# A graph layer on one core: the aggregation as a loop over ten groups, and expert rows stored for each choice

## The chip, the core and the metric

The kernel runs on one core of a Trainium2 chip (trn2). The metric is the device time of one execution in microseconds (us). The engines are TensorE (PE, with its weight loads PEld), VectorE (DVE), ScalarE (ACT), GpSimd (POOL, which issues the indirect DMAs) and SyncE (SP, which issues the plain DMAs). Each works through its own instructions in order and waits on semaphores that the others or the DMA engines raise.

## What is computed

N = 3125 nodes of C = 256 features, E = 53125 edges sorted by destination, 16 experts, two of them chosen for each node.

```python
xn = layernorm(x)
# graph part: the kernel projects first, y = xn @ W.T, then gathers rows of y
agg[n] = sum over edges e with src[e] == n of edge_weight[e] * xn[dst[e]]
x1 = x + agg @ W.T + b + linear_attention_block(xn)     # attention, merge, norm, MLP, norm
n3 = layernorm(x1)
probs = softmax(n3 @ gate_w + gate_b);  two largest, scaled to sum 1
hidden_e = silu(n3 @ w1[e]) * (n3 @ w2[e])
out = x1 + sum over the two chosen e of gate_e * (hidden_e @ w3[e])
```

## The kernel before, in words

The work comes in five stages, and every engine has its own function of the block in which its instructions stand in the order of execution.

**Start.** SP loads x in five turns of five tiles (a tile is 128 nodes) and the three edge arrays (L282, L283). The edges lie as 128 partitions of COLS = 416: one DMA takes 127 whole rows, a second the 293 edges of the last. DVE normalises x, PE projects it to keys and to y = xn W.T, and SP stores y to DRAM (L308 to L311). Meanwhile DVE, ACT and PE make the lists of the first two edge groups.

**Aggregation.** The edges are cut into NG = 13 groups of 128 x GE = 4096. For every group a list is made that orders its edges by their 25 bins (a bin is a tile of 128 nodes): `count_bins` (L959) compares and scans, `find_places` (L967) gives each edge its place, `make_records` (L986) builds for each of four chunks of eight columns the fields spread over tiles, ACT's `slot_hot` (L383) a one-hot of the slot by Abs and Relu, PE's `reorder` (L651) multiplies the two, and `make_list` (L999) copies the result out of PSUM. With the list POOL gathers GT = 32 tiles of 128 rows of y (`gather`, L571), one indirect DMA for each tile. DVE then makes a one-hot of the node for each tile, already multiplied by the edge weight (`hot_row`, L1069; `hot_cross`, L1074, for the 24 tiles in which a bin begins), PE multiplies it with the gathered rows (`add_up`, L722; L732 and L747), and DVE adds the product to agg (`evict_row`, L1079; `evict_pair`, L1085). PSUM banks are used in a ring of four. All 13 groups are written out one after another; the list of group g+2 is made while group g is added up, and the gathers of g+2 wait for that list and for the matmuls of group g, whose buffer they fill. The last two groups make no list. The copies KV and KVd that the dense stage needs stand behind group 0.

**Dense stage.** A loop of five turns (L849, L1246): attention, norms and the MLP. After each turn SP stores the new x1 into sum_rows and n3 into n3_rows (`store_n3`, L313).

**Routing.** DVE finds the two experts, the gates and a slot for each choice (L1253 to L1391). PE turns the slots around by matmuls: which token stands in each slot (L867) and with which gate (L875, from three bf16 pieces of each gate, made by `gated_slots`, L1366).

**Experts.** ETILES = 64 tiles of 128 slots. For each, SP loads three weight matrices of 512 KB into one of WS = 4 places (L344 to L358), POOL gathers the token rows (`e_gather`, L594), PE transposes (L887) and projects (L899, L909), ACT and DVE apply silu and the product, and DVE takes the result out of PSUM, multiplied by the gate (`e_result`, L1406). POOL adds it to sum_rows by an indirect DMA with addition (`e_add`, L598), which waits for the addition before it; `e_result` waits for the addition two tiles back. At the end SP copies sum_rows to out (L362 to L366).

## Time and profile before

| | us |
|---|---|
| median of the runs (3) | 1604.51 |
| lowest and highest | 1599.64, 1613.85 |
| the profiled execution | 1604.85 |
| its span in the trace | 1603.0 |
| PE busy | 1233.2 (77%) |
| DVE busy | 958.3 (60%) |
| POOL busy | 622.2 (39%) |
| ACT busy | 357.7 (22%) |

The mean granted clock of PE in that execution is 0.915 of the full one. The profile gives the span in stretches of time, the chain of work that ended last followed back from the end, groups of equal instructions by line, and the instructions in order of time. A busy share is a mean over stages with different limits, so each stage is read by itself. Times in the rows are microseconds from the start of the span, unless marked ns.

### The profile page before, as it was taken

To read this page: it belongs to the slowest core of one execution; us is meant where nothing else is said; L and a number is where in the kernel's file an instruction comes from. 1 tells how busy PE (TensorE), PEld (TensorE's weight loads), DVE (VectorE), ACT (ScalarE), POOL (GpSimd) and SP (SyncE) were. 2 spreads that over 40 slices of the span, in tenths; PEclk is the share of its full clock that TensorE was granted. 3 is DMA by queue.
4 is the path that set the end of the run, shared out by engine and by line. 5 is a ranking of instruction groups with operands and counts; after the bars stand their busy time and mean duration, and the time that the engine had idled before them with its cause. 6 is when DMAs were issued, how large, how long until landed. Compare 5 with 4: busy or idle time off the path is not lost.

```text
span 1603.0 us, 24358 instructions
## 1 busy us (share of the span) xinstructions
PE 1233.2 (77%) x7222; PEld 1028.6 (64%) x7222; DVE 958.3 (60%) x2643; ACT 357.7 (22%) x881; POOL 622.2 (39%) x586
## 2 busy tenths in 40 slices
PE   0589776777677667766798999995289889888894
PEld 0466564655465455545655898885278888888883
DVE  2952388889888888888898444565932222222221
ACT  0445232133113312320301334441101000100000
POOL 1520577657555754565460000000333343344332
PEclk9789787898899889999999999997589999999997
DMA  4100233223222322222230000000369999999994
GB/s 120 59 33 33 81 103 101 86 68 104 67 69 76 96 68 68 86 86 67 69 96 1 18 18 33 33 33 29 118 211 309 282 278 274 289 288 297 273 275 118
DMA packets 118093, 192.88 MB, mean 120 GB/s; under 512 B 13290, under 2 KB 69310, under 8 KB 117966
## 3 DMA queue, kind: packets, MB, share of 16 engines
q1 hardware_dynamic: 85758, 120.62, 22.3%
q0 software_dynamic: 32256, 71.34, 17.3%
q8 instruction: 34, 0.56, 0.1%
q14 instruction: 45, 0.37, 0.1%
HBM read 173.92 MB, written 21.19 MB: 122 GB/s over the span
## 4 chain that ended last, share of the span: by engine, by line
PE 36%; DMA 23%; DVE 23%; issue 8%; DVEq 6%; POOL 2%; SPq 1%; ACT 1%; POOLq 0%; ACTq 0%
DMA sum_rows<-arena,back_at 22%; PE psum L732 8%; PE psum L747 6%; PE psum L798 6%; PE psum L657 5%; DVE agg L1083 4%; PE psum L806 3%; DVE record L995 2%; DVE agg L1089 2%; PE psum L678 2%; POOL arena L577 2%; DVE arena L1413 2%; DVE in_tile L989 2%; DVE hot L1071 1%; DVEq L1098 1%
## 5 line engine op out<-in xcount | busy, mean ns | idle before, releaser
L577 POOL DMA_INDIRECT arena<-y_rows,gather_i x416 | 408.1, 981 | 336.5 <-DVEq L1018 132.0
L732 PE MATMUL psum<-arena,hot 128*128 128x256 f32 x832 | 271.0, 470 | 139.6 <-DVE hot L1071 80.5
L732 PEld LDWEIGHTS psum<-arena,hot 128*128 128x128 f32 x832 | 173.8, 229 | 225.5 <-DVE hot L1071 121.4
L388 ACT ACTIVATE in_slot<-iota,place_f 128x128 f32<-128x128 f32 x416 | 127.0, 387 | 456.2 <-DVE place_f L984 401.4
L602 POOL DMA_INDIRECT sum_rows<-arena,back_at x64 | 101.6, 1587 | 237.5 <-DVE arena L1413 209.6
L747 PE MATMUL psum<-arena,hot 128*128 x624 | 162.2, 396 | 38.6 <-DVE hot L1076 35.3
L1083 DVE TENSOR_TENSOR agg<-psum,agg 128x256 f32 x416 | 176.0, 423 | 23.1 <-PE psum L732 22.1
L899 PEld LDWEIGHTS psum<-arena 128*128 128x128 f32 x1536 | 180.4, 193 | 5.2 <-issue 2.9
L899 PE MATMUL psum<-arena 128*128 128x128 f32 x1536 | 180.9, 276 | 2.3 <-DVE arena L1397 2.3
L747 PEld LDWEIGHTS psum<-arena,hot 128*128 128x128 f32 x624 | 110.3, 191 | 79.7 <-issue 68.9
L1413 DVE TENSOR_SCALAR arena<-psum,slot_gate 128x256 f32<-128x256 f32 x64 | 31.0, 484 | 217.1 <-DMA sum_rows<-arena,back_at 207.6
L1071 DVE TENSOR_SCALAR hot<-iota,node_in_bin,weight 128x128 f32<-128x128 f32 x416 | 145.2, 355 | 24.3 <-issue 24.0
L590 POOL TENSOR_TENSOR xnT<-xnT,token 128x1600 bf16<-128x1600 bf16 x2 | 10.5, 5265 | 304.0 <-DVE xnT L1364 304.0
L520 ACT ACTIVATE arena<-psum 128x512 f32<-128x512 f32 x64 | 38.2, 597 | 392.7 <-PE psum L899 392.7
L657 PE MATMUL psum<-record,in_slot 128*128 128x96 f32 x832 | 109.0, 288 | 13.3 <-DVE record L995 13.3
L1089 DVE TENSOR_TENSOR agg<-psum,agg 128x512 f32<-128x512 f32 x156 | 106.8, 685 | 20.6 <-PE psum L747 20.3
L657 PEld LDWEIGHTS psum<-record,in_slot 128*128 128x128 f32 x832 | 106.5, 203 | 16.0 <-DVE record L995 13.7
L1076 DVE TENSOR_SCALAR hot<-iota_all,node,weight 128x128 f32<-128x128 f32 x312 | 98.5, 355 | 8.0 <-issue 7.8
L909 PE MATMUL psum<-arena 128*128 128x256 f32 x384 | 94.9, 392 | 0.0
L1404 DVE TENSOR_TENSOR arena<-psum,arena 128x512 f32<-128x512 f32 x64 | 44.2, 691 | 69.5 <-PE psum L899 67.3
L595 POOL DMA_INDIRECT xnT<-n_rows,token_of x64 | 65.9, 1030 | 32.5 <-issue 16.5
L909 PEld LDWEIGHTS psum<-arena 128*128 128x128 f32 x384 | 72.2, 198 | 8.6
(203 smaller groups left out, 1655.8 us busy)
## 6 DMA issues: line engine op xcount, KB each, us to landing
arena<-in_L_ffn_w_dram SPq DMA_DIRECT2D x144, 512.0 KB, 5.6
xnT<-in_L_ffn_w_dram SPq DMA_DIRECT2D x48, 512.0 KB, 5.5
arena<-y_rows,gather_i POOLq DMA_INDIRECT x416, 2.8
agg<-in_x_dram SPq DMA_DIRECT2D x4, 640.0 KB, 10.3
y_rows<-arena SPq DMA_DIRECT2D x4, 640.0 KB, 3.4
sum_rows<-agg SPq DMA_DIRECT2D x4, 640.0 KB
n_rows<-arena SPq DMA_DIRECT2D x4, 640.0 KB
w<-in_L_mix_W_dram SPq DMA_DIRECT2D x1, 1024.0 KB, 7.4
```

The source lines that it names most:

```text
L388: act.activation(in_slot[k % 2][:, c, :], iota[:, :], ACT.Abs, bias=place_f[:, k * CH + c:k * CH + c + 1])
L577: pool.indirect_dma_start(rows[h][:, t, :], None, y_rows, bass.IndirectOffsetOnAxis(ap=gather_i[h][:, t:t + 1], axis=0)).then_inc(gathered ...
L602: pool.indirect_dma_start(sum_rows, bass.IndirectOffsetOnAxis(ap=back_at[:, n:n + 1], axis=0), e_y[:, n % 2, :], None, compute_op=ALU.add) ...
L657: last = pe.matmul(in_order, in_slot[k % 2][:, c, :], record[k % 2][:, c, :, :].rearrange("p f t -> p (f t)"), start=(k == 0 and c == 0), ...
L732: pe.matmul(bank_of(g, t // 2)[:, (t % 2) * C:(t % 2 + 1) * C], hot[:, n % HOTS, :], rows[h][:, t, :], start=True, stop=True).then_inc(met, 1)
L747: pe.matmul(bank_of(g, unit)[:, (b % 2) * C:(b % 2 + 1) * C], hot[:, n % HOTS, :], rows[h][:, bass.ds(row_of[b], 1), :].rearrange("p t c - ...
L899: last = pe.matmul(bank[b][:, m * P:(m + 1) * P], w[s][:, k * EH + m * P:k * EH + (m + 1) * P], e_xT[:, h, k * P:(k + 1) * P], start=(k == ...
L909: last = pe.matmul(bank[6 + h][:, 0:C], e_hid[:, h, k * P:(k + 1) * P], e_w3[s][:, k * C:(k + 1) * C], start=(k == 0), stop=(k == EHC - 1))
L1071: dve.tensor_scalar(hot[:, n % HOTS, :], iota[:, :], node_in_bin[g % 2][:, t:t + 1], weight[g % 2][:, t:t + 1], ALU.is_equal, ALU.mult).th ...
L1076: dve.tensor_scalar(hot[:, n % HOTS, :], iota_all[:, (b + 1) * P:(b + 2) * P], node[g % 2][:, bass.ds(col, 1)], weight[g % 2][:, bass.ds(c ...
L1083: dve.tensor_tensor(own, bank_of(g, t // 2)[:, (t % 2) * C:(t % 2 + 1) * C], own, ALU.add).then_inc(evicted, 1)
L1089: dve.tensor_tensor(own, bank_of(g, GT // 2 + a), own, ALU.add).then_inc(evicted, 1)
```

## The change

Two parts of the kernel are rewritten.

The aggregation has NG = 10 groups of 42 columns and runs as a loop over pairs of groups on every engine, so its waits compare semaphores with values from registers. The edge array is laid out with 420 columns in a row, 126 whole rows and a rest of 205, and is padded to 12 groups by larger memsets; lists are made for groups 2 to 11 inside the loop, though 10 and 11 are never used. A list now has six chunks of seven columns, and a record is one instruction for all three fields. The one-hots are made six at a time without the weight; ACT instead multiplies the gathered rows by the weight (`scale_rows`), and copies the node columns of the 24 crossing tiles (`cross_nodes`). The ring has six banks. DVE takes two evictions for each bank with a drain behind each. The gathers of g+2 wait for the list alone. The KV copies stand behind the last group.

Expert rows are no longer added to sum_rows: each goes, without its gate, to a row of its own in chosen_rows (choice, node), from a ring of four buffers, and no store waits for another. The stores of x1 and the matmuls for the gates of the slots are gone. At the end SP reads the rows of both choices back, five tiles a DMA, DVE multiplies them by the gates and adds them to x1 in agg, and SP stores out.

```diff
-    NG = 13
-    COLS = -(-E // P)
-    GE = COLS // NG
+    NG = 10
+    GE = -(-E // (P * NG))
+    COLS = GE * NG
+    ALL_COLS = GE * (NG + 2)
+    FULL = E // COLS
+    REST = E - FULL * COLS
-    CH = 8
+    CH = 7
+    HB = 6
+    ROW_BATCHES = GT // HB
+    BATCHES = (GT + CROSS) // HB
-    RING = 4
+    UNITS = (GT + CROSS) // 2
+    RING = 6
...
-                sp.dma_start(a[0:P - 1, :], b[0:(P - 1) * COLS].rearrange("(p c) -> p c", c=COLS)).then_inc(edges_loaded, 16)
+                sp.dma_start(a[0:FULL, 0:COLS], b[0:FULL * COLS].rearrange("(p c) -> p c", c=COLS)).then_inc(edges_loaded, 16)
...
-            pool.memset(edge_i[96:P, :, LAST_ROW:COLS], 0)
-            pool.memset(edge[96:P, 2, LAST_ROW:COLS], 0.0)
+            pool.memset(edge_i[:, :, :], 0)
+            pool.memset(edge[:, 2, :], 0.0)
```

ACT, in the aggregation:

```diff
-            for g in range(2, NG):
-                for k in range(CHUNKS):
-                    slot_hot(g, k)
+            def scale_rows(times, h, q):
+                act.wait_ge(gathered[h][q], 16 * HB * times)
+                act.nop(nofuse=True)
+                for t in range(q * HB, (q + 1) * HB):
+                    last = act.activation(rows[h][:, t, :], rows[h][:, t, :], ACT.Copy, scale=weight[h][:, t:t + 1])
+                last.then_inc(scaled, 1)
...
+            def ahead(g, times, h):
+                scale_rows(times, h, 0)
+                cross_nodes(g + 1, h)
+                scale_rows(times, h, 1)
+                scale_rows(times, h, 2)
+                slot_hot(g + 2, 0)
+                scale_rows(times, h, 3)
+                slot_hot(g + 2, 1)
+                scale_rows(times, h, 4)
+                slot_hot(g + 2, 2)
+                scale_rows(times, h, 5)
+                slot_hot(g + 2, 3)
+                scale_rows(times, h, 6)
+                slot_hot(g + 2, 4)
+                slot_hot(g + 2, 5)
+
+            with act.Fori(0, NG // 2 - 1) as i:
+                ahead(2 * i, i + 1, 1)
+                ahead(2 * i + 1, i + 2, 0)
```

POOL, PE and DVE, in the aggregation:

```diff
-                if g >= 2:
-                    pool.wait_ge(met, (g - 1) * STEPS)
...
+            def add_up(g, h):                       # PE
+                for b in range(BATCHES):
...
+                    pe.wait_ge(hot_ready, g * BATCHES + b + 1)
+                    if b < ROW_BATCHES:
+                        pe.wait_ge(scaled, g * ROW_BATCHES + b + 1)
+                    for n in range(HB):
+                        step = b * HB + n
+                        if n % 2 == 0:
+                            pe.wait_ge(evicted, g * UNITS + step // 2 + 1)
+                            pe.nop(nofuse=True)
...
+                    if b == 2:
                         prefix(g + 2)
+                    if b >= 5:
+                        reorder(g + 2, b - 5)
...
+            def hot_batch(h, b):                    # DVE
...
+                dve.tensor_tensor(into, iota[:, :].unsqueeze(1).to_broadcast([P, HB, P]), nodes.unsqueeze(2).to_broadcast([P, HB, P]),
+                                  ALU.is_equal).then_inc(hot_ready, 1)
...
+                    for unit in range(b * HB // 2, (b + 1) * HB // 2):
+                        dve.wait_ge(met, g * UNITS + unit + 1)
+                        dve.nop(nofuse=True)
+                        if unit < GT // 2:
+                            for n in range(2):
...
+                                last = dve.tensor_tensor(own, bank_of(h, unit)[:, n * C:(n + 1) * C], own, ALU.add)
+                                if n == 0:
+                                    dve.drain()
...
+                        last.then_inc(evicted, 1)
+                        dve.drain()
+                    if b == 0:
+                        count_bins(g + 2)
+                    if b == 3:
+                        find_places(g + 2)
+                    if 4 <= b < 4 + CHUNKS:
+                        make_records(g + 2, b - 4)
+                make_list(g + 2, h)
```

The experts and the end:

```diff
-                pool.wait_ge(e_out_sb, n + 3)
-                if n >= 1:
-                    pool.wait_ge(e_added, 16 * n)
-                pool.indirect_dma_start(sum_rows, bass.IndirectOffsetOnAxis(ap=back_at[:, n:n + 1], axis=0), e_y[:, n % 2, :], None,
-                                        compute_op=ALU.add).then_inc(e_added, 16)
+                pool.wait_ge(e_out_sb, n + WS + 1)
+                pool.indirect_dma_start(chosen_rows, bass.IndirectOffsetOnAxis(ap=back_at[:, n:n + 1], axis=0), e_y[:, n % WS, :], None)\
+                    .then_inc(e_saved[n % WS], 16)
...
+            for s in range(WS):                     # SP
+                sp.wait_ge(e_saved[s], 16 * (ETILES // WS))
+            for i in range(TURNS):
+                whole = U if i < TURNS - 1 else U - 1
+                for c, to in ((0, back0[i]), (1, back1[i])):
+                    first = (c * NT + i * U) * P
+                    sp.dma_start(to[:, 0:whole, :], chosen_rows[first:first + whole * P, :].rearrange("(t p) c -> p t c", p=P)).then_inc(chosen_back[i], 16)
+                    if whole < U:
+                        first += whole * P
+                        sp.dma_start(to[0:LAST, whole, :], chosen_rows[first:first + LAST, :]).then_inc(chosen_back[i], 16)
...
+            for i in range(TURNS):                  # DVE
+                dve.wait_ge(chosen_back[i], 32 if i < TURNS - 1 else 64)
+                for c, a in ((0, back0[i]), (1, back1[i])):
+                    for j in range(U):
+                        t = i * U + j
+                        done = dve.scalar_tensor_tensor(agg[:, t, :], a[:, j, :], gates[:, c, t:t + 1], agg[:, t, :], ALU.mult, ALU.add)
+                    if c == 0:
+                        dve.drain()
+                done.then_inc(out_ready, 1)
```

## Rows read from the trace of the kernel before

**Rows 1.** The chain that ended last, by engine and line, share of the span
```profile
DMA sum_rows<-arena,back_at 22%; PE psum L732 8%; PE psum L747 6%; PE psum L798 6%; PE psum L657 5%; DVE agg L1083 4%; PE psum L806 3%; DVE record L995 2%; DVE agg L1089 2%; PE psum L678 2%; POOL arena L577 2%; DVE arena L1413 2%; DVE in_tile L989 2%; DVE hot L1071 1%; DVEq L1098 1%
```
**Rows 2.** POOL in order of time, one aggregation group: start, length, idle before
```profile
522.82 0.95 POOL L577 DMA_INDIRECT arena<-y_rows,gather_i  x1 [13.98 <-DVEq L1018]
...
562.38 0.96 POOL L577 DMA_INDIRECT arena<-y_rows,gather_i  x1 [0.30 <-issue]
577.30 0.95 POOL L577 DMA_INDIRECT arena<-y_rows,gather_i  x1 [13.95 <-DVEq L1018]
```
**Rows 3.** Stretches: busy us (count) of PE, PEld, DVE, ACT, POOL; PEclk, DMA share, GB/s
```profile
10.00:12.00 2.00, 0.00 (x0) 0.00 (x0) 0.00 (x0) 0.00 (x0) 0.00 (x0) 1.00 0.07 26
...
26.00:28.00 2.00, 0.00 (x0) 0.00 (x0) 0.00 (x0) 0.00 (x0) 0.00 (x0) 1.00 0.98 276
...
523.00:577.00 54.00, 39.62 (x186) 30.24 (x186) 48.28 (x137) 13.91 (x36) 30.90 (x32) 0.91 0.27 79
...
1300.00:1400.00 100.00, 88.52 (x649) 83.54 (x648) 23.59 (x47) 8.96 (x15) 40.92 (x32) 0.98 0.94 283
```
**Rows 4.** PE in order of time in the experts: up-projections of two tiles
```profile
1308.73 3.73 PE L899 MATMUL psum<-arena 128*128 128x128 f32 x32
...
1314.25 3.73 PE L899 MATMUL psum<-arena,xnT 128*128 128x128 f32 x32
```
**Rows 5.** The chain that ended last, in order of time: start, length, what
```profile
14.83 16.46 DMA edge<-in_edge_weight_dram
...
172.85 1.15 POOL arena L577
...
211.96 0.96 POOL arena L577
...
213.22 2.76 DMA arena<-y_rows,gather_i
...
563.35 1.76 PE psum L657 x16
565.11 0.47 PE psum L747 x2
...
575.45 0.19 DVE gather_i L1004
...
869.92 4.37 PE psum L765 x39
...
1160.07 0.20 DVE token_of L1379
...
1171.67 5.31 PE psum L899 x32
```
**Rows 6.** The end of the experts in order of time, all engines
```profile
1578.47 1.89 PE L909 MATMUL psum<-xnT,arena 128*128 128x256 f32 x8
...
1586.83 1.55 POOL L602 DMA_INDIRECT sum_rows<-arena,back_at  x1 [2.95 <-DMA sum_rows<-arena,back_at]
1590.63 0.61 SPq L363 DMA_DIRECT2D out_dram<-sum_rows  x1
```
**Rows 7.** Groups by line: count, busy us, mean ns of one, idle before
```profile
L1083 DVE TENSOR_TENSOR agg<-psum,agg 128x256 f32 x416 | 176.0, 423 | 23.1 <-PE psum L732 22.1 <-issue 0.8
...
L1089 DVE TENSOR_TENSOR agg<-psum,agg 128x512 f32<-128x512 f32 x156 | 106.8, 685 | 20.6 <-PE psum L747 20.3
...
L1413 DVE TENSOR_SCALAR arena<-psum,slot_gate 128x256 f32<-128x256 f32 x64 | 31.0, 484 | 217.1 <-DMA sum_rows<-arena,back_at 207.6 <-PE psum L909 9.6
...
L961 DVE TENSOR_TENSOR in_bin<-edge_i,iota 128x800 f32<-128x800 f32 x13 | 12.8, 984 | 0.2
...
L510 ACT ACTIVATE xnT<-xnT,token 128x1600 bf16<-128x1600 bf16 x2 | 3.3, 1628 | 28.0 <-DVE xnT L1364 27.9
```
**Rows 8.** ACT in order of time: two slot_hot steps begin
```profile
51.62 2.43 ACT L388 ACTIVATE in_slot<-iota,place_f 128x128 f32<-128x128 f32 x8
...
55.08 2.43 ACT L388 ACTIVATE in_slot<-iota,place_f 128x128 f32<-128x128 f32 x8
```

More of the change, by code:

```diff
@@ L390, in slot_hot, with cross_nodes @@
                 act.activation(in_slot[k % 2][:, :, :], in_slot[k % 2][:, :, :], ACT.Relu, scale=-1.0, bias=1.0).then_inc(slot_hot_ready, 1)
+            def scale_rows(times, h, q):
+                act.wait_ge(gathered[h][q], 16 * HB * times)
+                act.nop(nofuse=True)
+                for t in range(q * HB, (q + 1) * HB):
+                    last = act.activation(rows[h][:, t, :], rows[h][:, t, :], ACT.Copy, scale=weight[h][:, t:t + 1])
+                last.then_inc(scaled, 1)
+            def cross_nodes(g, h):
+                act.wait_ge(list_ready, g + 1)
+                act.nop(nofuse=True)
+                _, col_of = nc.values_load_multi_w_load_instructions(
+                    cross_col[h][0:1, :], engines=(mybir.EngineType.Activation,), min_val=0, max_val=GT,
+                    skip_runtime_bounds_check_because="tiles are clipped when the list is made")
+                for b in range(CROSS):
+                    last = act.activation(cross_node[h][:, b:b + 1], node[h][:, bass.ds(col_of[b], 1)], ACT.Copy)
+                last.then_inc(cross_ready, 1)
             def keep_turned(i):
@@ L582, in _ @@
             pool.wait_ge(y_stored[1], 32)
-            for g in range(NG):
-                gather(g)
+            gather(0, 0)
+            gather(1, 1)
+            with pool.Fori(0, NG // 2 - 1) as i:
+                for h in range(2):
+                    gather(2 * i + h + 2, h)
+            pool.wait_ge(list_ready, NG + 2)
+            pool.iota(spare_row[:, :], [[P, ETILES]], base=(2 * NT + 1) * P, channel_multiplier=1, allow_small_or_imprecise_dtypes=True)
+            pool.drain()
             for c in range(2):
@@ L753, in _ @@
-            for g in range(NG):
-                add_up(g)
+            def add_up(g, h):
+                for b in range(BATCHES):
+                    if b == ROW_BATCHES:
+                        _, row_of = nc.values_load_multi_w_load_instructions(
+                            cross_row[h][0:1, :], engines=PE, min_val=0, max_val=GT - 1,
+                            skip_runtime_bounds_check_because="tiles are clipped when the list is made")
+                    pe.wait_ge(hot_ready, g * BATCHES + b + 1)
[5 more added lines that the diff above has]
+                            pe.wait_ge(evicted, g * UNITS + step // 2 + 1)
+                            pe.nop(nofuse=True)
+                        of_tile = (rows[h][:, step, :] if step < GT else
+                                   rows[h][:, bass.ds(row_of[step - GT], 1), :].rearrange("p t c -> p (t c)"))
+                        last = pe.matmul(bank_of(h, step // 2)[:, (n % 2) * C:(n % 2 + 1) * C], hot[:, (h * BATCHES + b) % 2, n, :], of_tile,
+                                         start=True, stop=True)
+                        if n % 2 == 1:
+                            last.then_inc(met, 1)
+                    if b == 2:
+                        prefix(g + 2)
+                    if b >= 5:
+                        reorder(g + 2, b - 5)
@@ L756, in _ @@
+            with pe.Fori(0, NG // 2) as i:
+                for h in range(2):
+                    add_up(2 * i + h, h)
             pe.wait_ge(weights_loaded, 16 * 11)
-            pe.wait_ge(evicted, NG * EVICTS)
+            pe.wait_ge(evicted, RING + NG * UNITS)
             pe.wait_ge(kvd_ready, 1)
@@ L870, in _ @@
             last.then_inc(tokens_summed, 1)
-            for c in range(2):
-                pe.wait_ge(gates_made, 3 * c + 3)
-                for t in range(NT):
-                    tokens = P if t < NT - 1 else LAST
-                    last = pe.matmul(bank[7][:, 64:64 + 3 * ETILES], in_place[0:tokens, c, t, :],
-                                     gated[0:tokens, c, t, :, :].rearrange("p b n -> p (b n)"),
-                                     start=(c == 0 and t == 0), stop=(c == 1 and t == NT - 1))
-            last.then_inc(gates_summed, 1)
             def e_turn(n, q, s):
@@ new lines, in _ @@
+            dve.wait_ge(base_ready, 1)
+            dve.wait_ge(kv_made, 1)
+            dve.drain()
+            hot_batch(0, 0)
+            with dve.Fori(0, NG // 2) as i:
+                for h in range(2):
+                    add_up(2 * i + h, h)
+            for m in range(KC):
+                dve.tensor_scalar(KV[:, m, 0:P], bank[6][:, (m + 1) * P:(m + 2) * P], 1.0 / N, None, ALU.mult)
+                dve.tensor_copy(KV[:, m, P:P + 1], bank[6][:, m:m + 1])
+            dve.drain()
+            for a in range(HPC):
+                own = slice(a * HD, (a + 1) * HD)
+                dve.tensor_copy(KVd[own, :, a * HD:(a + 1) * HD], KV[own, :, a * HD:(a + 1) * HD])
+                dve.tensor_copy(KVd[own, :, P + a:P + a + 1], KV[own, :, P:P + 1])
```

383 lines of the change are left out of this document (149 added, 234 removed).

## The prediction

> **What bounds the kernel now.** I read the chain of work by line first: over a fifth of the span is the DMA that adds expert rows into sum_rows, one after another, and the rest is spread over TensorE (PE) and VectorE (DVE) lines of the aggregation [rows 1]. Then the stages. One group of the aggregation takes 54.5 us from the first gather of one group to that of the next; GpSimd (POOL) issues its 32 gathers in 39.6 us of them, then sits idle for 13.95 us until DVE has made the next list [rows 2]. In that period DVE is busy 48.3 us of 54 and PE 39.6 us [rows 3]: DVE, handing to PE and back, is the bound, and the gathers have room. In the expert stage PE is busy 88.5 us of 100 and the DMA engines 94% [rows 3]; two neighbouring tiles begin 5.52 us apart when nothing holds PE [rows 4], while 64 tiles take 408.7 us, 6.39 each, from the first up-projection to the end of the last down-projection [rows 5, 6]. DVE spends 207.6 us in front of the result copy waiting for the adds [rows 7]. The start waits till 31.3 us for the edges [rows 5].
>
> **The start: -16 us.** The edges are loaded 127 rows at a time. At 10 to 12 us the DMA engines are busy 7%, about one of sixteen, at 26 GB/s; loads of x in 128 rows run at 98% and 276 GB/s [rows 3]. 127 is prime and 128 divides by 16. The new load has 126 rows, which can be cut into 14 equal parts. Bounds: one engine as before (0 us), or the 640 KB at some 250 GB/s behind the first x load, landing near 8 us (-23). I take the second. The larger memsets (about 1 us) are inside those 8 us. Against it, group 0 now takes six record steps instead of four on arrays 1.31 times as wide, DVE +6 us, and PE's part is about even. Net -16, between +2 and -20. The Trainium skill (DMA: Bandwidth & Descriptors, "Why a DMA increments its semaphore by 16 and not by 1") says that a DMA uses the largest number of engines, up to 16, that divides its slowest dimension, and gives 127 partitions as one engine. By it 126 rows use 14. The trace agrees for 127, with its 7% [rows 3].
>
> **The aggregation: +74 us.** The order on ScalarE (ACT) closes a cycle that was not there before. ACT now scales the gathered rows of group g+1 six at a time, and its hand-written order puts the last two of six slot_hot steps of group g+2 behind the last six rows of g+1. The list of g+2 needs those steps, and the gathers of g+2 wait for that list. So a period is, in series:
> - 42 gathers: 41 x 1.27 us = 52.1 (the 32 before went 1.26 to 1.28 apart [rows 2, 5]);
> - landing of the last, 4.0 us from its start (211.96 to 215.98 [rows 5]);
> - six scalings. The step of eight Abs of 128 columns takes 2.43 us, so 0.30 each [rows 8]; a copy with a scale of 1,600 columns takes 1.63 [rows 7]. For 256 columns I take 0.41, six are 2.5;
> - slot_hot 4: the old step came 3.46 us after the one before [rows 8]; with 7 for 8 it is 3.1;
> - PE: the next-to-last reorder (eight matmuls took 1.76 [rows 5], seven of 126 columns 1.6), the last cross batch of six (one took 0.47 [rows 5]; 2.9), the last reorder 1.6: 6.1. The last slot_hot is ready inside this. PE sat idle before, so I add 1.4 for a lower clock (granted 0.91 in this stage [rows 3]);
> - the list: 1.85 from its first copy to the next gather [rows 2, 5].
> The sum is 71.0; with register waits and the turn of the loop 72. Without the lower clock it is 70.
> DVE must fit into that. A row batch: six one-hots in one instruction of 768 columns (0.98 for 800 in the old count [rows 7]) 0.9, and three units of two evictions of 0.42 with a drain behind each, 1.1 a unit: 4.2; seven are 29.4. A cross batch 0.9 + 3 x (0.69 + 0.16) = 3.4; four are 13.8. Counting and places are five array instructions of 1,050 columns, three at that price and two, scan and reduction, at up to twice it: 9 with their small ones, an estimate. Six records 10.2, list 1.7, register loads 2.4, cross subtraction 0.4. Sum 67 (the drain's 0.07 to 0.16 us is an estimate from the gaps between the rows; at 0 it is 61, at 0.3 it is 76). So DVE, at 67, is hidden behind the 72, with 5 us to spare; ACT has 44 us of work and PE some 43.
> The old last two groups made no lists; now lists for groups 10 and 11 are made and dropped, so no group is short. From first gather to the dense stage: groups 0 and 1 gather back to back, 83 x 1.27 + 4.0 = 109.4, and the tail above of 15: 125; eight periods of 72: 576; the last group by DVE alone 68; the KV copies, formerly inside group 0, 2. Sum 771, against 697.1 before (172.85 to 869.92 [rows 5]).
>
> **Dense stage: 0.** The store of the sums leaves the queue of SyncE (SP); DVE and PE waited for neither.
>
> **Routing and experts: -52 us.** The gate products and their matmuls go. token_of was ready at 1160.3 and the first up-projection began at 1171.67 [rows 5]; six short DVE instructions are added, but three of 1.8 us ahead of it go, so tokens come 0.8 us sooner, and then only gather, turn and copy remain: the first up-projection 6 us sooner. A store needs no earlier store, so the wait of 207.6 us ends; POOL's row gathers, which queued behind the waiting adds, go out in time. What is late next is PE at 5.52 a tile [rows 4], or the DMA engines: 94% of 6.3 us is 5.9 us a tile, of which an add may cost what a gather does (27% of 54 us over 32 gathers, 0.46 us [rows 3]), or twice that. A store at the price of a gather then leaves 5.45 to 5.9. I take 5.75 a tile: 368 instead of 408.7, with 1 us for a low clock at the start -40. Bounds 5.52 (-54) and 6.1 (-18). Behind the last matmul (1580.36) the last add landed at 1590.63, because two adds queued; now copy 0.6, issue and landing 3.8 (1586.83 to 1590.63 [rows 6]): -6.
>
> **The end: +26 us.** Before, the copy of sum_rows to out took 12.4 us from 1590.63 to the end at 1603.0 [rows 6]. Now 6.4 MB is read back: at the 276 GB/s of the x loads [rows 3] 23.2 us, 2 to start, 3 for pieces of 53 rows (53 is prime too), then ten multiply-adds of the last turn, 4.2 (0.42 each, as an eviction [rows 7]), and a store of some 5.6. That is 38. If the read goes at 310 GB/s and the short pieces cost nothing it is 32, without overlap in the queue 46. The multiply-adds of the first four turns lie beside the reads.
>
> **Sum.** -16 + 74 - 52 + 26 = +32. The profiled execution took 1604.85 us (its span 1603.0 and 1.85 around it), 0.3 above the median of 1604.51. Forecast 1637.
>
> **Rivals.**
> - DVE becomes the bound. For it: 54 drains a group, each emptying the pipeline in front of a wait on a register. It decides from 72 us of DVE work; at a drain's price of 0.3, 76 a period, and 75 in the last group: 8 x 4 + 7 = +39, 1676. Against: in the traced dense loop the gaps are near 0.1 to 0.16.
> - Not slower: the 0.30 us between two gathers goes in the looped code. 84 gathers then start 0.96 apart, 26 us less in groups 0 and 1; a period of gathers and tail is 59, below DVE's 67, so 8 x 5 = 40 less: 1571. It decides as soon as a gather repeats in less than 1.16 (period 67). Against it: the gap is in every row of the old queue [rows 2].
> - The last rows don't hold the list: ACT would have to run slot_hot 4 and 5 ahead of them. Period 67 by DVE, 1597. Against: the order in the code.
> - The DMA engines bound the experts at 6.1 a tile: +22, 1659. For it: 94% busy now [rows 3].
> - The edges stay on one engine: +17, 1654.
>
> **How the numbers follow.** Forecast 0.50 (its own range 1610 to 1664, of which a fifth lies below 1620), DVE 0.15, gathers faster 0.08, list not held 0.09, DMA bound 0.12, edges slow 0.06. A measurement here tells about 1%: 1588 to 1620 is no change. Faster: 0.08 and part of the cases at 1597: 0.12. Same: the rest of those and a third of the forecast's low side: 0.22. Slower: 0.66. Range 1594 to 1672.
>
> **What would show it.** Right: edges landed before 10 us; first gather of the aggregation near 157; gaps of some 18 us between the last gather of a group and the first of the next, with slot_hot and reorder in them; 72 us a group; up-projections 5.5 to 5.9 apart; 38 us behind the last store. Wrong: a period under 67 or above 76, POOL without that gap, or PE in the experts still waiting for rows.

## The result

| | before | after |
|---|---|---|
| median of 10 runs, us | 1603.2 | 1650.47 |
| lowest and highest | 1595.4, 1613.85 | 1646.86, 1655.18 |
| the profiled execution, and its span | 1604.85, 1603.0 | 1652.15, 1650.4 |
| mean granted clock of PE | 0.915 | 0.881 |

The changed kernel is slower: 1.0284 times the time before, 95% interval 1.0254 to 1.0313. The forecast was 1637 in a range of 1594 to 1672.

The two traces, cut where the prediction cut them (us):

| stage | before | after | difference | forecast |
|---|---|---|---|---|
| start to first gather | 172.85 | 155.09 | -17.8 | -16 |
| first gather to dense stage | 697.1 | 802.6 | +105.5 | +74 |
| dense stage, to the first logits row behind it | 240.4 | 243.0 | +2.6 | 0 |
| routing and experts, to the last landed store | 480.3 | 414.4 | -65.9 | -52 |
| end | 12.4 | 35.3 | +23 | +26 |
| sum | | | +47.4 | +32 |

The chain that ended last, by line, of the changed kernel; its first entry in [rows 1] was the DMA into sum_rows with 22%, and that is gone. The gathers (L615) and the up-projections (L930) lead it:

```profile
POOL arena L615 14%; PE psum L930 14%; PE psum L940 7%; PE psum L838 5%; DVE agg L1138 4%; PE psum L783 3%; PE psum L700 3%; PE psum L846 3%; DVEq L1146 2%; DVE agg L1144 2%; DVEq L1140 2%; PE psum L721 2%; DVE in_tile L1023 1%; PE psum L73
```

The chain in order of time, as in [rows 5] (start, length, what). The edges land at 7.99 instead of 31.3. The rows from 639.35 to 655.74 are the end of one period of the aggregation: the last gather lands, ACT scales six rows (the last three shown), makes one more slot_hot step (L386, L388), PE does a reorder, a cross batch and the last reorder (L700, L783, L700), and DVE begins the list.

```profile
4.01 3.98 DMA edge<-in_edge_weight_dram
...
155.09 1.12 POOL arena L615
...
639.35 2.88 DMA arena<-y_rows,gather_i
...
643.62 1.20 ACT arena L394 x3
644.82 2.04 ACT in_slot L386 x7
...
646.93 0.96 ACT in_slot L388
...
647.98 2.56 PE psum L700 x14
650.54 3.49 PE psum L783 x12
654.03 1.57 PE psum L700 x14
...
655.74 0.20 DVE gather_i L1038
...
957.71 7.16 PE psum L805 x40
...
1254.35 6.42 PE psum L930 x32
...
1630.24 9.41 DMA arena<-chosen_rows
```

POOL in order of time, as in [rows 2] (start, length, idle before). Each row with an idle time of 17 to 20 us is the first gather of a group: three periods, of 74.37, 75.47 and 74.40 us. They alternate in what holds them: in the four periods of 74.4 us (from 283.47, 433.68, 583.77 and 733.61) the chain that ended last runs through the gathers, the landing, ACT and PE; in the three of 75.5 to 75.8 us between them it holds no gather and runs through DVE, with 4.1 us of PE. The two long gathers at 666.90 and 669.20 are taken up at the end.

```profile
283.47 0.95 POOL L615 DMA_INDIRECT arena<-y_rows,gather_i  x1 [17.69 <-DVEq L1052]
...
583.77 0.95 POOL L615 DMA_INDIRECT arena<-y_rows,gather_i  x1 [19.86 <-DVEq L1052]
...
658.14 0.94 POOL L615 DMA_INDIRECT arena<-y_rows,gather_i  x1 [17.68 <-DVEq L1052]
...
666.90 1.99 POOL L615 DMA_INDIRECT arena<-y_rows,gather_i  x1 [0.30 <-issue]
669.20 2.05 POOL L615 DMA_INDIRECT arena<-y_rows,gather_i  x1 [0.31 <-issue]
...
733.61 0.95 POOL L615 DMA_INDIRECT arena<-y_rows,gather_i  x1 [18.60 <-DVEq L1052]
...
808.01 0.95 POOL L615 DMA_INDIRECT arena<-y_rows,gather_i  x1 [17.71 <-DVEq L1052]
```

DVE in order of time at the turn of its loop. Between the last row of the list at 657.18 and the next one-hot batch it does nothing that has a row for 4.69 us: the branch, and the loads of the tile numbers into registers.

```profile
657.18 0.17 DVE L1051 TENSOR_TENSOR cross_col<-start_i 1x24 int32<-1x24 int32 x1
662.04 0.96 DVE L1113 TENSOR_TENSOR early<-iota,node_in_bin 128x768 f32<-128x768 f32 x1 [4.69 <-issue]
...
666.82 1.25 DVE L994 TENSOR_TENSOR in_bin<-edge_i,iota 128x1050 f32<-128x1050 f32 x1 [0.22 <-issue]
668.15 2.35 DVE L998 TENSOR_TENSOR_SCAN count<-in_bin 128x1050 f32<-128x1050 f32 x1
```

Two stretches, with the columns of [rows 3]: a period, and the same 100 us of the experts. DVE's rows fill 54.84 of 75.47 us, which looks like slack and, as the experiments show, is none. In the experts PE now has no gap, and the DMA engines move 334 GB/s instead of 283.

```profile
658.14:733.61 75.47, 47.83 (x227) 38.91 (x226) 54.84 (x99) 37.72 (x114) 44.37 (x42) 0.86 0.25 74
1300.00:1400.00 100.00, 100.00 (x761) 96.21 (x760) 26.30 (x55) 10.75 (x18) 35.35 (x36) 1.00 0.98 334
```

PE in the experts, as in [rows 4]: neighbouring tiles begin 5.52 us apart.

```profile
1300.92 3.73 PE L930 MATMUL psum<-arena 128*128 128x128 f32 x32
...
1306.44 3.73 PE L930 MATMUL psum<-arena 128*128 128x128 f32 x32
```

Groups by line, as in [rows 7]. The result copy (L1421) waits for PE alone; the 207.6 us in front of its forerunner are gone.

```profile
L615 POOL DMA_INDIRECT arena<-y_rows,gather_i x420 | 436.6, 1040 | 354.2 <-DVEq L1052 146.9 <-issue 125.3 <-PE psum L733 81.9
...
L1421 DVE COPY arena<-psum 128x256 f32<-128x256 f32 x64 | 27.2, 425 | 60.3 <-PE psum L940 60.3
```

### The profile page after: what moved, and what is told of

Read it like the earlier page. It is cut to its first block, busy times and chain, and to the rows that moved or that the text cites. A ratio compares the mean times of both kernels' runs of the same rounds, so it can differ in the third digit from the quotient of the medians.

```text
span 1650.4 us, 25755 instructions
## 1 busy us (share of the span) xinstructions
PE 1202.4 (73%) x7202; PEld 1049.4 (64%) x7202; DVE 921.1 (56%) x1957; ACT 591.6 (36%) x1649; POOL 607.3 (37%) x589
## 4 chain that ended last, share of the span: by engine, by line
PE 43%; DVE 18%; POOL 14%; issue 10%; DVEq 9%; DMA 2%; ACT 2%; SPq 1%; ACTq 0%; POOLq 0%
POOL arena L615 14%; PE psum L930 14%; PE psum L940 7%; PE psum L838 5%; DVE agg L1138 4%; PE psum L783 3%; PE psum L700 3%; PE psum L846 3%; DVEq L1146 2%; DVE agg L1144 2%; DVEq L1140 2%; PE psum L721 2%; DVE in_tile L1023 1%; PE psum L730 1%; PE psum L667 1%
## 5 line engine op out<-in xcount | busy, mean ns | idle before, releaser
L615 POOL DMA_INDIRECT arena<-y_rows,gather_i x420 | 436.6, 1040 | 354.2 <-DVEq L1052 146.9
L783 PE MATMUL psum<-arena,early 128*128 128x256 f32 (+1 forms) x1320 | 376.0, 444 | 193.3 <-DVE early L1113 169.4
L783 PEld LDWEIGHTS psum<-arena,early 128*128 128x128 f32 x1320 | 287.6, 225 | 259.4 <-issue 213.3
L394 ACT ACTIVATE arena<-arena,weight 128x256 f32<-128x256 f32 x420 | 175.1, 495 | 332.4 <-DMA arena<-y_rows,gather_i 332.3
L700 PE MATMUL psum<-record,in_slot 128*128 128x126 f32 x1008 | 143.9, 301 | 87.9 <-DVE record L1030 58.9
L700 PEld LDWEIGHTS psum<-record,in_slot 128*128 128x128 f32 x1008 | 132.5, 211 | 106.1 <-issue 105.1
L930 PEld LDWEIGHTS psum<-arena 128*128 128x128 f32 x1536 | 181.5, 194 | 4.9 <-issue 2.5
L930 PE MATMUL psum<-arena 128*128 128x128 f32 x1536 | 182.0, 277 | 1.9 <-DVE arena L1407 1.9
L386 ACT ACTIVATE in_slot<-iota,place_f 128x128 f32<-128x128 f32 x504 | 154.2, 387 | 75.3 <-DVE place_f L1018 61.6
L644 POOL DMA_INDIRECT chosen_rows<-arena,edge x64 | 63.4, 990 | 219.8 <-DVE arena L1421 215.1
L1030 DVE TENSOR_TENSOR record<-in_tile,edge 128x882 f32<-128x882 f32 x72 | 85.1, 1182 | 31.7 <-issue 17.8
L1113 DVE TENSOR_TENSOR early<-iota,node_in_bin 128x768 f32<-128x768 f32 x71 | 67.7, 953 | 46.0 <-issue 44.2
L639 POOL DMA_INDIRECT xnT<-n_rows,edge x64 | 62.2, 972 | 28.5 <-issue 18.9
L388 ACT ACTIVATE in_slot<-in_slot 128x896 f32<-128x896 f32 x72 | 68.4, 950 | 4.9
L838 PE MATMUL psum<-xnT,w 128*128 (+1 forms) x400 | 61.4, 276 | 0.0
```

The lines of the kernel that those rows point to most:

```text
L386: act.activation(in_slot[k % 2][:, c, :], iota[:, :], ACT.Abs, bias=place_f[:, k * CH + c:k * CH + c + 1])
L388: act.activation(in_slot[k % 2][:, :, :], in_slot[k % 2][:, :, :], ACT.Relu, scale=-1.0, bias=1.0).then_inc(slot_hot_ready, 1)
L394: last = act.activation(rows[h][:, t, :], rows[h][:, t, :], ACT.Copy, scale=weight[h][:, t:t + 1])
L615: pool.indirect_dma_start(rows[h][:, t, :], None, y_rows, bass.IndirectOffsetOnAxis(ap=gather_i[h][:, t:t + 1], axis=0)).then_inc(gathered ...
L700: last = pe.matmul(in_order, in_slot[k % 2][:, c, :], record[k % 2][:, c, :, :].rearrange("p f t -> p (f t)"), start=(k == 0 and c == 0), ...
L783: last = pe.matmul(bank_of(h, step // 2)[:, (n % 2) * C:(n % 2 + 1) * C], hot[:, (h * BATCHES + b) % 2, n, :], of_tile, start=True, stop=True)
```

## The experiments

Each was timed beside the kernel before on the same chip; ratios are to that kernel, with 95% intervals. Where a time is compared with the changed kernel, the two were not timed side by side: experiments 2, 3 and 5 come out 14, 19 and 52 us shorter by their medians, 12, 15 and 48 by the ratios, and 16, 12 and 52 in the traces.

**1. The edge loads alone.** In the kernel before:

```diff
-                sp.dma_start(a[0:P - 1, :], b[0:(P - 1) * COLS].rearrange("(p c) -> p c", c=COLS)).then_inc(edges_loaded, 16)
+                for r0, r1 in ((0, P - 16), (P - 16, P - 1)):
+                    sp.dma_start(a[r0:r1, :], b[r0 * COLS:r1 * COLS].rearrange("(p c) -> p c", c=COLS)).then_inc(edges_loaded, 16)
```

> The kernel before, with each 127-row load of the edge arrays cut into one of 112 rows and one of 15. Theory: the 127 rows went through one DMA engine, and that held up the whole first list. The edges then land near 8 us instead of 31, the first gather comes 15 to 23 us sooner (at 150 to 158 us instead of 173), nothing behind it changes, and the run is 15 to 20 us shorter than the kernel before. Rival 1: the start is set by the loads and statistics of x, which the edges only run beside: first gather within 5 us of 173, run within 5 us. Rival 2: the edges are still slow, since what held them was the number of descriptors of one row each: landing stays above 20 us.

Measured 1574.36 against 1601.15 us, ratio 0.9835 (0.9802 to 0.9868): 26.8 us less, more than the theory's 15 to 20. The chain of waits of this run:

```profile
4.68 3.16 DMA edge<-in_edge_weight_dram
```

and its POOL in order of time:

```profile
146.93 1.15 POOL L578 DMA_INDIRECT arena<-y_rows,gather_i  x1 [79.48 <-DMA y_rows<-arena]
```

The edges land at 7.84 us, 23.5 us sooner, and the first gather comes 25.9 us sooner, where the theory had 15 to 23: the whole of the earlier landing reaches it, and 2.4 us more that no run explains. Both rivals fall. The Trainium skill (DMA: Bandwidth & Descriptors, "Why a DMA increments its semaphore by 16 and not by 1") gives one engine for 127 rows and 16 for 112; the trace agrees, with 31.3 and 7.84 us. In the changed kernel only 17.8 us of it are left at the first gather: some 8 us go, where the prediction took 6 for six record steps on wider arrays. No run has these steps alone.

**2. The order on ScalarE alone.** In the changed kernel:

```diff
                 slot_hot(g + 2, 1)
-                scale_rows(times, h, 4)
                 slot_hot(g + 2, 2)
-                scale_rows(times, h, 5)
+                scale_rows(times, h, 4)
                 slot_hot(g + 2, 3)
-                scale_rows(times, h, 6)
+                scale_rows(times, h, 5)
                 slot_hot(g + 2, 4)
                 slot_hot(g + 2, 5)
+                scale_rows(times, h, 6)
```

> The changed kernel with another order on ScalarE alone: in a period all six slot_hot steps of the list after next stand ahead of the last six row scalings, and the scaling of rows 24 to 29 stands behind the third step instead of ahead of it; work and buffers are the same. Theory: a period of 75 us is held by the cycle gathers, landing, last scalings, slot_hot 4 and 5, reorder, list, gathers. The steps are then held by the gathers of rows 30 to 35 at the most, some 10 us sooner, so the list waits for VectorE alone; the gap between two groups' gathers falls from 18 us to some 8 to 14, the period to VectorE's 71 to 74 us, the run is 8 to 25 us shorter than the changed kernel. Rival: VectorE already bounds the period (its records come last in half of the groups): period stays at 74 to 76, the run within 4 us of the changed kernel.

Measured 1636.11 us, ratio 1.0212 (1.018 to 1.0244), 14 us under the changed kernel, which the theory allows. But its POOL in order of time says where they came from:

```profile
644.12 0.94 POOL L615 DMA_INDIRECT arena<-y_rows,gather_i  x1 [15.80 <-DVEq L1052]
...
719.83 0.94 POOL L615 DMA_INDIRECT arena<-y_rows,gather_i  x1 [19.87 <-DVEq L1052]
...
792.30 0.95 POOL L615 DMA_INDIRECT arena<-y_rows,gather_i  x1 [15.79 <-DVEq L1052]
```

The periods are 75.71 and 72.47 us, in turn; the gap between two groups' gathers is still 16 to 20 us. Nine us of the gain are in the first two groups (119.4 instead of 128.4 us from the first gather to that of group 2); the periods fell by only 1.1 us on the mean. With the cycle opened, DVE is late on its own: the chain that ended last runs through DVE in all seven periods, and no gather is in it. Its rows in that period follow each other with gaps of 0.17 to 0.33 us nearly throughout, and the few longer ones are its loop turn and its register loads:

```profile
648.28 0.96 DVE L1113 TENSOR_TENSOR early<-iota,node_in_bin 128x768 f32<-128x768 f32 x1 [4.95 <-issue]
...
701.35 0.47 DVE L1023 TENSOR_TENSOR in_tile<-place_i,iota 128x294 f32<-128x294 int32 x1
702.13 1.08 DVE L1030 TENSOR_TENSOR record<-in_tile,edge 128x882 f32<-128x882 f32 x1 [0.31 <-issue]
703.12 0.95 DVE L1113 TENSOR_TENSOR early<-iota,cross_in_bin 128x768 f32<-128x768 f32 x1
...
704.91 0.69 DVE L1144 TENSOR_TENSOR agg<-psum,agg 128x512 f32<-128x512 f32 x1 [0.23 <-issue]
```

So the theory holds for the first groups; in the periods, which it put at 71 to 74, the rival is the nearer. DVE needs 72.5 us a group and 3.2 more where its loop turns, not 67.

**3. Straight code.** In the changed kernel, on all four engines, as here on DVE:

```diff
-            with dve.Fori(0, NG // 2) as i:
+            for i in range(NG // 2):
```

> The changed kernel with its four loops over the groups of the aggregation (one on each engine) written out as straight code with constant group numbers; order, buffers and the two lists that nobody reads stay. Theory: the cycle through the gathers and ScalarE sets the period, and the turn of the loop on VectorE (about 4.5 us every second group) lies beside it: period 73.5 to 75, the run 0 to 8 us shorter than the changed kernel. Rival: VectorE with its loop turns and waits on registers is the bound: the period loses 2.3 us and more on the mean, and the run 15 to 30 us.

Measured 1631.48 us, ratio 1.019 (1.0156 to 1.0223), 19 us less, with a wide spread of 1628 to 1641. The median is the rival's; the seven periods are the theory's: list 2 to list 9 take 517.9 us (284.64 to 802.56), 74.0 each instead of 74.9. Its profiled execution is at the upper end of the spread and shows 12 us, half of them in the last two groups. Which of the two held the periods, the chain of the profiled execution tells: in every one of the seven it runs through the gathers, the landing, ACT and PE, with 1.5 to 2.1 us of DVE. With its loop and its register waits gone DVE is no longer the later one, and the cycle is, so here the theory has the mechanism and the rival the median. The chain by line from 284.64 to 802.56, and the gather of list 9:

```profile
by line: POOL arena L615 50.9%; issue 20.1%; PE psum L783 8.1%; PE psum L700 7.9%; DMA arena<-y_rows,gather_i 3.8%; ACT in_slot L386 2.8%; ACT arena L394 2.5%; ACT in_slot L388 1.3%; ACTq L387 0.5%; DVEq L1120 0.3%; DVE gather_i L1038 0.3%;
...
802.56 0.94 POOL L615 DMA_INDIRECT arena<-y_rows,gather_i  x1 [16.41 <-DVEq L1052]
```

**4. Experts and end alone.** The kernel before with the changed kernel's routing, experts and end, as in the last part of the diff ahead of the prediction; aggregation and start stay.

```diff
-                pool.indirect_dma_start(sum_rows, bass.IndirectOffsetOnAxis(ap=back_at[:, n:n + 1], axis=0), e_y[:, n % 2, :], None,
-                                        compute_op=ALU.add).then_inc(e_added, 16)
+                pool.indirect_dma_start(chosen_rows, bass.IndirectOffsetOnAxis(ap=back_at[:, n:n + 1], axis=0), e_y[:, n % WS, :], None)\
+                    .then_inc(e_saved[n % WS], 16)
```

> The kernel before up to and with its dense stage, and behind that the changed kernel's routing, experts and end: rows stored to one row for each choice, gates applied to rows read back. Theory: the parts add up. Start and aggregation stay those of before (first gather near 173, dense stage from near 870), routing and experts take 62 to 70 us less than before, the end 21 to 26 more: 36 to 48 us shorter than the kernel before, 1555 to 1568 us. Rival: the gain in the experts belonged in part to the changed aggregation in front of it (another clock, another place of the weights in the queue of SyncE): up-projections 5.8 us apart or more, the run less than 25 us shorter than the kernel before.

Measured 1555.42 us, ratio 0.9711 (0.9681 to 0.9741): 45.7 us less, as the theory had it. Routing and experts take 413.9 us (480.3 before, 414.4 in the changed kernel) and the end 35.7 (12.4 and 35.3). A stretch of 100 us of its experts, columns as in [rows 3]:

```profile
1250.00:1350.00 100.00, 100.00 (x765) 96.32 (x764) 26.05 (x54) 11.24 (x19) 35.78 (x37) 1.00 0.98 332
```

PE is full here too, so the gain belongs to the experts and not to what stands ahead of them.

**5. Order and straight code together.** Both edits of 2 and 3.

> The changed kernel with both edits, the order on ScalarE of the second experiment and the straight loops of the third, which alone gave 14 and 19 us. Theory: two bounds lie within 3 us of each other in a period, the cycle through ScalarE at 74 to 75 us and VectorE at 72.5 to 75.7, so either edit alone only uncovers the other. Together: VectorE's rows without register waits and loop turns add up to about 68 us, with the start of a group 69 to 70; seven periods then save 35 to 40 us, the first two groups 9, the last two 5 to 8: 42 to 58 us less than the changed kernel, more than the 33 of the two edits added up. Rival: the gains overlap or merely add, since a third bound (TensorE behind the gathers) lies near 73: 20 to 34 us less.

Measured 1598.46 us, ratio 0.9982 (0.9961 to 1.0002): 52 us less than the changed kernel, where the two alone add up to 33. POOL of this run:

```profile
626.77 0.95 POOL L615 DMA_INDIRECT arena<-y_rows,gather_i  x1 [12.74 <-DVEq L1052]
...
766.85 0.94 POOL L615 DMA_INDIRECT arena<-y_rows,gather_i  x1 [12.79 <-DVEq L1052]
```

All seven periods are 69.7 to 70.1 us, and the chain runs through DVE in all of them. By line, from 277.10 to 766.85:

```profile
by line: DVE agg L1138 20.5%; DVEq L1140 13.0%; DVEq L1146 12.1%; issue 11.6%; DVE agg L1144 11.3%; DVEq L1120 4.7%; DVE in_tile L1023 4.1%; DVEq L1138 3.2%; DVE place_i L1013 3.0%; DVE in_bin L994 1.8%; DVE count L1008 1.8%; DVE count L100
```

DVE's rows fill as much as in the second experiment, 109.6 us of two periods in each; its gaps fell from 38.6 us (571.67 to 719.83 there) to 30.5 (556.71 to 696.82 here). The pieces against the changed kernel: first two groups 120.6 instead of 128.4, seven periods 489.8 instead of 524.5, from list 9 to the dense stage 140.1 instead of 149.7; together 52. Two bounds of nearly one size, each hiding what the other would give back: the rival, 20 to 34 us, falls.

**6. No spare lists.** As 5, and counting, places, records, slot_hot steps, reorders and list are left out where nobody reads them, as here:

```diff
-                    if b == 0:
+                    if g + 2 < NG and b == 0:
                         count_bins(g + 2)
```

> As the fifth experiment, and without the lists of groups 10 and 11, which nobody reads (their counting, places, records, slot_hot steps and reorders). Theory: VectorE bounds, and one list is 3.6 + 5.7 + 6 x 1.75 + 1.9 = some 22 us of its rows, so the last two groups lose up to 44 us; if TensorE or ScalarE hold them in part, less: 32 to 44 us less than the fifth experiment. Rival: the lists lie beside other work of those two groups (PE, the last gathers): under 12 us.

Measured 1556.39 us, ratio 0.9717 (0.968 to 0.9754): 42 us less than the fifth, as the theory had it; the rival falls. From list 9 (766.85 above, 762.81 here) to the dense stage it takes 99.0 us instead of 140.1. POOL, then the chain, of this run:

```profile
762.81 0.94 POOL L619 DMA_INDIRECT arena<-y_rows,gather_i  x1 [12.79 <-DVEq L1056]
```

```profile
861.81 7.12 PE psum L809 x40
```

**7. The parts that gained.** The fourth with the edge loads of the first.

> The fourth experiment (aggregation of the kernel before, experts and end of the changed one) with the edge loads of the first (112 and 15 rows in place of 127). Theory: start, aggregation and experts follow each other and share nothing, so 26.8 and 45.7 us add up: 70 to 75 us less than the kernel before, 1525 to 1535 us. Rival: an earlier start only moves the wait elsewhere (weights, x), under 60 us less.

Measured 1532.77 us against 1600.75, ratio 0.9567 (0.953 to 0.9603): 68 us less, 2 short of the expected band. The product of the two single ratios, 0.9551, lies in the interval: the parts add up within what is measured.

**8. The pieces of 53 rows.** As 7, with

```diff
-                        sp.dma_start(to[0:LAST, whole, :], chosen_rows[first:first + LAST, :]).then_inc(chosen_back[i], 16)
+                        for r0, r1 in ((0, LAST // 16 * 16), (LAST // 16 * 16, LAST)):
+                            sp.dma_start(to[r0:r1, whole, :], chosen_rows[first + r0:first + r1, :]).then_inc(chosen_back[i], 16)
```

and the same for the store of out.

> The seventh experiment with each piece of 53 rows at the end (two reads of chosen_rows, one store of out) cut into 48 rows and 5. Theory: 53 rows go through one DMA engine, as 127 did, and the last read, 9.4 us from issue to landing, is held by that; the read lands 2 to 5 us sooner and the last store 1 to 3: 3 to 8 us less than the seventh. Rival: the read is bound by all 6.4 MB at some 265 GB/s and the short pieces lie beside it: within 2 us of the seventh.

Measured 1528.78 us, ratio 0.9543 (0.9507 to 0.9579), 4.0 less than the seventh; the two intervals overlap, so the trace has to carry it. The chain of the seventh ends in the last read:

```profile
1496.96 0.37 SPq L360
...
1512.38 9.39 DMA arena<-chosen_rows
```

That of the eighth runs from the first read through the multiply-adds of DVE:

```profile
1499.20 0.37 SPq L360
1499.62 5.66 DMA arena<-chosen_rows
1505.30 0.49 DVE agg L1418
...
1524.81 1.19 DVE agg L1418 x3
```

From the first read's issue to the end of the multiply-adds it takes 29.0 us in the seventh (1496.96 to 1526.0) and 26.8 in the eighth (1499.20 to 1526.0), and from there to the end of the span 6.5 and 4.0. The short pieces cost 4.7 us, and behind them stand the 50 multiply-adds. This is the fastest kernel of the study: 0.954 of the time before, where the change as a whole gave 1.028.

**9. Short one-hot rows.** In the changed kernel:

```diff
-                dve.tensor_tensor(into, iota[:, :].unsqueeze(1).to_broadcast([P, HB, P]), nodes.unsqueeze(2).to_broadcast([P, HB, P]),
-                                  ALU.is_equal).then_inc(hot_ready, 1)
+                for n in range(HB):
+                    last = dve.tensor_scalar(into[:, n, :], iota[:, :], nodes[:, n:n + 1], None, ALU.is_equal)
+                last.then_inc(hot_ready, 1)
```

> The changed kernel with each one-hot batch (one instruction of 768 columns that compares two arrays) made by six instructions of 128 columns that compare with a column of scalars, as the kernel before made its one-hots. In the changed kernel a gather issued beside a wide VectorE row ends 0.75 to 0.83 us after that row, never sooner, and gathers take 1.04 us on the mean against 0.98 before. Theory: the gather on GpSimd is held until the wide row is over; with short rows it is held less, the gathers' mean falls to 0.98 to 1.01 and the gathers that lie beside the one-hots from 1.18 to under 1.05, while those beside the scan stay near 1.55. As VectorE is nearly the bound, six short rows that take 0.1 to 1.0 us more than the wide one cost the run 5 to 50 us. Rival: the gathers are stretched by the traffic of the DMA engines or by how busy VectorE is as a whole: the mean stays at 1.03 or more.

Measured 1674.18 us, ratio 1.0435 (1.04 to 1.0471), 24 us more than the changed kernel. Its groups by line:

```profile
L615 POOL DMA_INDIRECT arena<-y_rows,gather_i x420 | 427.1, 1017 | 381.1 <-DVEq L1052 173.6 <-issue 125.2 <-DMA y_rows<-arena 82.2
```

By the mean the gathers are undecided: it fell from 1.040 to 1.017 us, between the two bands. Those that lie most beside a one-hot fell from 1.18 to 1.08, those beside the scan rose from 1.55 to 1.89. Row by row it is not: from 284 to 880 us 45 gathers take more than 1.05 us, and each ends 0.75 to 0.83 us behind a record (19), the comparison (8), the scan (8) or the product (7) of the counts, or the comparison in front of a record (3), that was running when it started. None of them ends so behind a short one-hot row, while 20 of the 60 long gathers of the changed kernel end so behind a wide one. A gather beside six short rows, from the timeline of this run:

```profile
689.99 0.95 POOL L615 DMA_INDIRECT arena<-y_rows,gather_i  x1 [0.30 <-issue]
690.04 1.27 DVE L1114 TENSOR_SCALAR early<-iota,node_in_bin 128x128 f32<-128x128 f32 x6
```

So the theory holds for the one-hots. The mean fell by less than it said because more gathers now meet the comparison of the counts (L994, 8 long ones instead of 1). On the bound it is plain: six rows take 1.26 us instead of 0.95, 11 x 0.31 = 3.4 a group, and the periods are 76.3 and 79.4 us, 3.8 more than the 72.5 and 75.7 of the second experiment, with the chain on DVE and PE and no gather in it. What DVE is given comes out at the end of the period.

## Why the prediction came out as it did

**Direction and range held, and the largest term was too small.** Of the 15 us that the sum lacks, the aggregation took 31.5 more than put down and the dense stage 2.6; routing and experts took 14 less, start and end together 5 less. That 34 us of one sign met 19 of the other is luck: without the 19 the sum would have been 34 us off, not 15.

**The start, -16 forecast, -17.8 measured.** The first experiment gives both halves apart: the 127 rows cost 26 us at the first gather, and the rest of the changed start takes back some 8. The rival "the edges stay on one engine" falls with the landing at 7.99.

**The aggregation, +74 forecast, +105.5 measured.** Term by term: groups 0 and 1 took 128.4 instead of 125, the seven periods 74.9 instead of 72, and what stands behind list 9 took 149.7 instead of 142. Two terms failed.
- "41 x 1.27 us = 52.1". In the period that begins at 583.77 the last gather is issued at 639.35, 55.6 us later, 1.36 apart: gathers that meet certain DVE rows are longer (last section). The other links of that cycle came near what was put down: landing 2.9 (4.0 forecast), scalings 2.6 (2.5), slot_hot 3.2 (3.1), PE 7.6 (6.1 and 1.4), list 2.5 (1.85). They sum to 74.4, the period. The 0.30 us between two gathers stands in the rows of the looped POOL too, so the rival "Not slower" falls.
- "Sum 67", DVE's work. It is 72.5, and 75.7 where the loop turns. A row batch with its three units takes 4.66 us (661.29 to 665.95 in the second experiment) and not 4.2, which over seven batches is 3.2 of the 5.5; the turn of the loop, 3.2 every second group, was not in the sum. Taken apart, the sum holds some 57 us of rows and 10 of drains and register loads (with drains at nothing it gives 59.5, not the 61 written there); in the second experiment the rows fill 54.8 us of a period and the gaps 17.7 to 20.9. The rows were right and the gaps put at about half. So the rival "DVE becomes the bound" was not apart from the forecast: DVE's 75.7 is the longer in one half of the periods, and its 72.5 lies 2 us under the cycle in the other. The rival "the last rows don't hold the list" was priced at 1597 by that 67; the second experiment made its condition true and gave 1636.

The prediction said that lists 10 and 11 are made and dropped, and gave them no price of their own. The sixth experiment does: 42 us. Order and loop are 52, and with both and the lists gone the new aggregation takes 709.5 us (152.33 to 861.81), 12 more than the old one.

**The dense stage, 0 forecast, +2.6.** The sum put nothing here, as DVE and PE wait for no store; what it left out is the clock. PE has no row in the 5.58 us in front of the stage, since the last list and the KV copies now stand there (1.28 us before). Its first 40 query matmuls then take 7.15 us at a mean granted clock of 0.64, between the levels of 1.2 and 2.4 GHz; before they took 4.70 at 1.00, the level of 2.4 GHz, and 7.15 x 0.64 is 4.6. These 2.45 us are nearly the whole 2.6. The sixth experiment shows the same, 7.12 us at 0.65. The stretch of the changed kernel, with the columns of [rows 3]:

```profile
957.70:964.85 7.15, 7.14 (x42) 7.15 (x43) 2.46 (x6) 1.51 (x4) 0.00 (x0) 0.64 0.00 0
```

**Routing and experts, -52 forecast, -65.9.** The wait for the adds went, and PE was next, not the DMA engines. "I take 5.75 a tile" was the mis-sized term: 5.52 to 5.56 was measured, its own lower bound, as the engines move 332 to 334 GB/s when PE doesn't wait and were not at their limit at 283 [rows 3]. The first up-projection came 7.7 us sooner (6 forecast), the end of the last store 5.1 (6). The rival "DMA bounds the experts" falls: the rows of PE have no gap, here and in the fourth experiment.

**The end, +26 forecast, +23.** The reads took 24.5 us from the first issue (1615.15) to the last landing (1639.65), where the sum has 28.2, the multiply-adds of the last turn 4.2 as forecast, the store 6.5 (5.6). The eighth experiment bears out that the 53-row pieces cost something: 4.7 us in its traces, forecast 3 for the reads.

**What stays open.** Why the straight code alone ran between 1628 and 1641 us, and so gave 19 us by its median and 12 in its profiled execution. And what the long gathers alone are worth to the period: a version without them that keeps DVE's work unchanged was not tried.

## What to carry to other kernels

Where two chains come within a few per cent of each other, price both as carefully, gaps included, and open both at once: either alone shows only a part (14 and 19 us here, 52 together). Read the chain period by period: that of the changed kernel alternates between the two, and its shares over the whole span hide it. An engine that is busy 73% by its rows can be the bound; look for rows of it that wait for another engine, and where there are none, its gaps are its own work. Split a change that mixes parts: two of these gained 27 and 46 us, and the third lost more than both.

## What the runs showed of the hardware

Gathers on POOL are held by rows of DVE that have two inputs in SBUF, the memory on the core, for as long as the row runs. In the changed kernel from 283 to 860 us, 60 of 334 gathers take more than 1.1 us.
Looped code costs DVE more than straight code beyond the turn of the loop. In the loop its waits compare with values in registers, in the straight code with constants: behind a pair of evictions the gap is 0.32 us in the looped code and 0.25 in the straight one, behind a crossing eviction 0.23 and 0.16, ahead of a record 0.31 and 0.14. Whether it is the wait or the making of the value, no run tells apart. With the loop turn this took 2.5 to 5.7 us from a period (72.5 and 75.7 to 70.0).
